# The end of a state-space layer, an attention layer and an expert layer: sums, key factors, probabilities and four banks

### What does this kernel compute?

```
x = layernorm(x + ssd(x))            # gated state-space layer; its output is scaled by
                                     # rsqrt(mean(yg * yg) + 1e-6) over 4096 features, then projected
x = layernorm(x + attention(x, ctx)) # 16 query heads, 4 key/value heads of 128; keys and queries are
                                     # RMS-normed and rotated; 512 keys: 256 of a context, 256 of x
                                     # probs = softmax(q k^T / sqrt(128)); attn = probs @ v; out = attn @ Wo
x = layernorm(x + moe(x))            # 8 experts, top 2, and a shared one (4 parts of 176), gated by a sigmoid:
                                     # out = sum_e share[e] * down_e(silu(gate_e x) * up_e x)
```

### Which lines change?

- The sum of squares is split: the products over the squares that GpSimd has added up come first, without a wait for the last pair, and those over the last pair follow. The context's first head is no longer projected ahead of them; three heads come before the turning of the normed x, the fourth behind it. The dummy products around that turning are gone.
- The own half of the transposed tokens is made by TensorE (products of x with the identity times the core's half mask) and copied by ScalarE; VectorE's own half of the untransposed tokens moves behind the attention loop.
- The first two groups of key and query factors keep their intermediate values in PSUM.
- Probabilities are scaled by ScalarE; VectorE makes the reciprocal alone.
- In the expert stage four PSUM banks take the gate and up products, turning and the down product stand three and four parts behind, and the sigmoid is made from an exponential, with the table for Silu brought in right behind it.

```diff
+def rsqrt_through_psum(v, link, out, half, part):
+    rsqrt_seed(v, link, out, half)
+    for _ in range(NEWTON):
+        link(v.scalar_tensor_tensor(out=part, in0=half, scalar=-1.0, in1=out, op0=ALU.mult, op1=ALU.mult))
+        link(v.tensor_tensor(part, part, out, ALU.mult))
+        link(v.scalar_tensor_tensor(out=out, in0=part, scalar=1.5, in1=out, op0=ALU.add, op1=ALU.mult))
...
             def sum_squares():
+                def add(tile, first):
+                    for t in range(NT):
+                        for f in range(2):
+                            mm = pe.matmul(psum[:, BC, t:t + 1], tile[:, f, t * P:(t + 1) * P], sh.ones[:, 0:1],
+                                           start=first and t == 0 and f == 0, stop=not first and f == 1, skip_group_check=True)
+                    return mm
                 pe.wait_ge(sq_added, NPAIR)
+                add(sq_sum, True)
                 pe.wait_ge(sq_done, NPAIR)
-                parts = [tile[:, f] for tile in (sq_sum, sq[:, (NPAIR - 1) % 2]) for f in range(2)]
-                for t in range(NT):
-                    for n, part in enumerate(parts):
-                        mm = pe.matmul(psum[:, BC, t:t + 1], part[:, t * P:(t + 1) * P], sh.ones[:, 0:1], start=n == 0, stop=n == len(parts) - 1)
-                mm.then_inc(sum_mm, 1)
+                add(sq[:, (NPAIR - 1) % 2], False).then_inc(sum_mm, 1)
...
                 if i == NPAIR + 1:
-                    context.tensor(pe, range(HEADS_FIRST))
                     sum_squares()
...
-            context.tensor(pe, range(HEADS_FIRST, KVH))
-            norm.tensor(pe, busy=(6, 8), spare=BC)
+            context.tensor(pe, range(HEADS_TURNED))
+            norm.tensor(pe)
...
+            def turn_own():
+                pe.wait_ge(came.normed, NT)
+                pe.wait_ge(sh.half_ident_made, 1)
+                for c in range(KC):
+                    for t in range(NT):
+                        mm = pe.matmul(psum[:, OWN, c * P:(c + 1) * P], x.tok[:, t, c * P:(c + 1) * P], sh.half_ident[:, t, :],
+                                       start=t == 0, stop=t == NT - 1)
+                mm.then_inc(own_mm, 1)
+            turn_own()
+            sh.context.tensor(pe, range(HEADS_TURNED, KVH))
...
+            def scale_probs(n):
+                act.wait_ge(inv_done, n + 1)
+                act.activation(prob[:, n % 2, :], prob[:, n % 2, :], ACT.Copy, scale=inv[:, n % 2:n % 2 + 1]).then_inc(scaled, 1)
...
-            sh.bring_in(act, ACT.Exp)
+            act.wait_ge(own_mm, 1)
+            act.activation(own.feat[:, :, :].rearrange("p c n -> p (c n)"), psum[:, OWN, 0:KC * P], ACT.Copy).then_inc(own_ready, 1)
+            sh.context.scalar(act, range(HEADS_READ, KVH))
...
+                if 0 <= n + 1 < QH:
+                    scale_probs(n + 1)
...
+                if end <= 2:
+                    half, part = (psum[:, SCORE + 1, k * NS:(k + 1) * NS] for k in range(2))
+                    link.wait()
+                    v.wait_ge(ctx_parts_done, KVH)
+                    link(v.tensor_scalar(half, flat(ms), 0.5 / HD, 0.5e-6, ALU.mult, ALU.add))
+                    rsqrt_through_psum(v, link, flat(rs), half, part)
+                    v.tensor_scalar(q_scale[:, first, :], rs[:, first, KT:NS], HD ** -0.5, None, ALU.mult).then_inc(factors_done, 1)
+                    return
...
-            take_own()
-            for g in range(KVH):
+            rotate_ctx(0)
+            came.split(v)
+            for g in range(1, KVH):
                 rotate_ctx(g)
...
-        GU, TURN, OUT, ROUTE = 0, 2, 4, 5
+        RING = 4
+        GU, TURN, OUT, ROUTE = 0, RING, RING + 2, RING + 3
...
-            act.activation(share[:, NE:NV], logit[:, NE:NE + 1].broadcast_to([P, NSH]), ACT.Sigmoid).then_inc(r_act, 1)
+            act.wait_ge(turned_over, 1)
+            act.activation(share[:, NE:NV], minus_gate[:, 0:1].broadcast_to([P, NSH]), ACT.Exp).then_inc(r_act, 1)
+            sh.bring_in(act, ACT.Silu)
```

More of the change, by code:

```diff
@@ L191, in __init__ @@
         self.ones = sb("ones", [P, P])
+        self.half_ident_made = self.sem("half_ident_made")
         self.stats = sb("stats", [P, NT, 6])
@@ L195, in __init__ @@
         self.rs_tmp = sb("rs_tmp", [P, 2, 16])
-        self.looked_at = sb("looked_at", [P, 1])
+        self.looked_at, self.looks = sb("looked_at", [P, 16]), 0
         self.psum = ctx.enter_context(nc.psum_tensor("psum", [P, 8, 512], F32))
@@ L202, in bring_in @@
     def bring_in(self, act, function):
-        act.activation(self.looked_at[:, :], self.ones[:, 0:1], function)
+        act.activation(self.looked_at[:, self.looks:self.looks + 1], self.ones[:, 0:1], function)
+        self.looks = self.looks + 1
     def keep_clock(self, pe, bank, products):
@@ L217, with __init__ @@
 class PostNorm:
-    def __init__(self, sh, tag, x, banks, parts=False, order=(0, 1)):
-        self.sh, self.x, self.banks, self.parts, self.order = sh, x, banks, parts, order[0:x.n]
+    def __init__(self, sh, tag, x, banks, order=(0, 1)):
+        self.sh, self.x, self.banks, self.order = sh, x, banks, order[0:x.n]
         self.y_ready = sh.sem(f"{tag}_y_ready")
@@ L241, in normalise, with split @@
         v.tensor_scalar(tok[:, t, :], tok[:, t, :], self.sh.mean_var[:, t, 0:1], rstd, ALU.subtract, ALU.mult).then_inc(self.normed, 1)
+    def split(self, v):
+        for t in range(self.x.n):
+            part = (slice(None), slice(None), slice(t * P, (t + 1) * P))
+            v.wait_ge(self.x_feat_ready, t + 1)
+            v.tensor_copy(self.x.hi[part], self.x.feat[part]).then_inc(self.hi_ready, 1)
+            v.wait_ge(self.hi_ready, t + 1)
+            v.tensor_tensor(self.x.lo[part], self.x.feat[part], self.x.hi[part], ALU.subtract).then_inc(self.lo_ready, 1)
     def vector(self, v, add=None, one_by_one=False):
@@ L262, in vector @@
             self.normalise(v, t, sh.rstd[:, t:t + 1])
[L263 to L268, removed]
     def tensor(self, pe, busy=(0, 0), spare=None):
@@ L965, in stage_token_experts @@
     sh.attention_late = ahead_attention(sh, sh.ctx)
+    sh.half_ident = sh.ctx.enter_context(nc.sbuf_tensor("half_ident", [P, PAIR, P], F32))
     sh.ssd_ctx = ExitStack()
@@ L997, in _ @@
             ssd_constants(pool, sh.ssd, tri, const)
+            shape = [P, PAIR, P]
+            pool.tensor_tensor(sh.half_ident[:, :, :], sh.ident[:, :].unsqueeze(1).broadcast_to(shape),
+                               sh.half[:, :].unsqueeze(2).broadcast_to(shape), ALU.mult).then_inc(sh.half_ident_made, 1)
             sh.rope.tables(pool)
@@ L1306, in tensor, with scalar @@
             project_kv(pe, self.sh, self.BANK + g, self.sh.attention.ctx_parts, g).then_inc(self.mm, 1)
-    def scalar(self, act):
-        for g in range(KVH):
+    def scalar(self, act, heads):
+        for g in heads:
             act.wait_ge(self.mm, g + 1)
@@ L1322 @@
 NPAIR = NF // 2
-HEADS_FIRST = 1
+HEADS_READ, HEADS_TURNED = 2, 3
 PH = 2 * HPT
@@ L1420, in stage_ssd @@
         conv, yg_done, seg_done, mat_done, v_link = (s("s_" + n) for n in ("conv", "yg_done", "seg_done", "mat_done", "v_link"))
-        norm = PostNorm(sh, "h", x, banks=(4, 5), parts=True)
-        context = ContextKV(sh, cum_rows[:, 0].rearrange("p t n h -> p (t n h)"))
+        norm = PostNorm(sh, "h", x, banks=(4, 5))
+        context = sh.context = ContextKV(sh, cum_rows[:, 0].rearrange("p t n h -> p (t n h)"))
         psum = sh.psum
@@ L1726, in step @@
                     act.activation(flat(sq[:, i % 2]), flat(yg[:, i % 2]), ACT.Square).then_inc(sq_done, 1)
+                if i == NPAIR:
+                    sh.bring_in(act, ACT.Exp)
                 if exists(0):
@@ L1764, in _ @@
             pipeline(NPAIR, step, 2)
-            context.scalar(act)
+            context.scalar(act, range(HEADS_READ))
             norm.scalar(act)
@@ L1986, in stage_attention @@
         s = sh.sem
-        (own_ready, x_mm, q_mm, kt_mm, qt_mm, s_mm, p_mm, pv_mm, wo_mm) = (s("a_" + n) for n in (
-            "own_ready", "x_mm", "q_mm", "kt_mm", "qt_mm", "s_mm", "p_mm", "pv_mm", "wo_mm"))
+        (own_mm, own_ready, x_mm, q_mm, kt_mm, qt_mm, s_mm, p_mm, pv_mm, wo_mm) = (s("a_" + n) for n in (
+            "own_mm", "own_ready", "x_mm", "q_mm", "kt_mm", "qt_mm", "s_mm", "p_mm", "pv_mm", "wo_mm"))
         (x_read, q_read, k_hi, q_hi, exp_done, p_turned, attn_read) = (s("a_" + n) for n in (
@@ L1992, in stage_attention @@
             "ctx_parts_done", "k_parts", "q_parts", "factors_done", "k_split", "q_split", "bias_done", "scaled", "v_link"))
-        k_sum, k_rot_done, q_rot_done = (s("a_" + n) for n in ("k_sum", "k_rot_done", "q_rot_done"))
+        k_sum, k_rot_done, q_rot_done, inv_done = (s("a_" + n) for n in ("k_sum", "k_rot_done", "q_rot_done", "inv_done"))
         psum = sh.psum
-        CTX, X, Q = ContextKV.BANK, 4, 6
+        CTX, X, Q, OWN = ContextKV.BANK, 4, 6, 7
         SCORE, K_TURN, Q_TURN, TURN, OUT, PV = 0, 2, 3, 4, 5, 6
@@ L2030, in norm_keys @@
```

(67 more changed lines are left out.)

### What does the profiler show before the change?

How to read it: one execution, slowest core, us unless ns; L and a number is a source line. 1 busy time by engine, 2 the same in 40 slices (tenths; PEclk the granted TensorE clock), 3 DMA queues, 4 the chain that set the end, 5 groups by cost and what they waited for, 6 DMA issues and landing times. The chain is left out here.

```text
span 439.2 us, 6870 instructions; the slowest of 8 cores (428.1 to 439.2 us)
## 1 busy us (share of the span) xinstructions
PE 380.1 (87%) x2336; PEld 295.5 (67%) x2336; DVE 300.8 (68%) x790; ACT 234.1 (53%) x530; POOL 183.2 (42%) x156
## 2 busy tenths in 40 slices
PE   7949787977798588799999999999999569997993
PEld 5623322666586467687888898888885469976772
DVE  2599999889665828996886877654379895635112
ACT  3898877021202077647688589575156546743220
POOL 0089999644100034867875956731105340000000
PEclk9969999999555598788888888888799998999897
DMA  6699100049500055212557364330049610000000
GB/s 160 217 243 324 31 0 1 1 98 319 180 3 2 0 153 145 92 51 46 127 138 147 84 156 96 114 80 25 1 122 302 148 24 1 1 0 1 0 0 13
DMA packets 28023, 40.06 MB, mean 91 GB/s; under 512 B 16092, under 2 KB 18044, under 8 KB 26877
## 3 DMA queue, kind: packets, MB, share of 16 engines
q1 hardware_dynamic: 27989, 39.62, 33.4%
HBM read 37.83 MB, written 0.21 MB: 87 GB/s over the span
## 5 line engine op out<-in xcount | busy, mean ns | idle before, releaser
L1854 DVE SCALAR_TENSOR_TENSOR s_acc<-psum,s_conv,s_acc 128x255 f32<-128x255 f32 (+2 forms) x96 | 38.8, 474 | 18.5 <-ACT s_acc L1672 18.5
L397 POOL TENSOR_TENSOR m_drive<-m_dtu,m_b_all 128x1024 f32<-128x1024 f32 x15 | 36.2, 2423 | 21.6 <-DVE m_dtu L650 21.6
L526 PE MATMUL psum<-m_read,ident 128*128 128x512 f32 x64 | 33.3, 647 | 12.0 <-DVE m_read L674 12.0
L1605 PE MATMUL psum<-s_ring_out,s_yg 128*128 128x256 f32 x128 | 37.3, 445 | 1.0 <-DVE s_yg L1909 1.0
L663 DVE TENSOR_TENSOR_SCAN m_state<-psum,m_drive 128x1024 f32<-128x1024 f32 x16 | 36.5, 2283 | 0.6 <-ACT psum L592 0.6
L592 ACT ACTIVATE psum<-m_dt,m_a 128x255 f32<-128x255 f32 x64 | 26.6, 462 | 9.7 <-DVE m_state L663 9.7
L1605 PEld LDWEIGHTS psum<-s_ring_out,s_yg 128*128 128x128 f32 x128 | 27.6, 224 | 5.8 <-issue 1.6
L526 PEld LDWEIGHTS psum<-m_read,ident 128*128 128x128 f32 x64 | 11.4, 197 | 26.9 <-DVE m_read L674 17.8
L1523 PE MATMUL psum<-x_feat,s_ring_in 128*128 128x256 f32 x96 | 28.4, 449 | 0.0
L1672 ACT ACTIVATE s_acc<-psum,s_conv 128x256 f32<-128x256 f32 x32 | 16.3, 559 | 19.2 <-PE psum L158 12.5
L211 PE MATMUL psum<-ones 128*128 128x128 f32 x138 | 20.8, 314 | 6.2 <-DVEq L1262 5.0
(11 more groups left out here) (378 smaller groups left out, 1088.7 us busy)
## 6 DMA issues: line engine op xcount, KB each, us to landing
s_ring_in<-in_s_w_in SPq DMA_DIRECT2D x32, 256.0 KB, 3.9
x_w_gu<-in_x_w_gu SPq DMA_DIRECT2D x1, 4224.0 KB
s_ring_out<-in_s_w_out SPq DMA_DIRECT2D x16, 256.0 KB, 4.3
x_w_dn<-in_x_w_dn SPq DMA_DIRECT2D x1, 2112.0 KB
f_d_w<-in_f_d_w SPq DMA_DIRECT2D x2, 1024.0 KB, 10.6
m_b_all<-m_bc_dram SPq DMA_DIRECT2D x4, 512.0 KB, 6.9
s_w_bc<-in_s_w_bc SPq DMA_DIRECT2D x1, 2048.0 KB, 9.8
a_w_q<-in_a_w_q SPq DMA_DIRECT2D x1, 2048.0 KB, 15.3
```

What stands on the lines that cost most here:

```text
L397: return eng.tensor_tensor(drive[:, n % SLOTS, :, :], dtu[:, :, :], b_all[:, n, :].unsqueeze(1).broadcast_to([P, MC, TOK]), ALU.mult)
L526: mm = pe.matmul(psum[:, Y + h, :], sh.ident[:, :], read[:, n % 2, part, :].rearrange("p m n -> p (m n)"), start=False, stop=n == MS - 1, ...
L1605: mm = pe.matmul(bank(OUT)[:, t, :], yg[:, i % 2, f, t * P:(t + 1) * P], w_out[:, i % RING_OUT, f, :], start=i == 0 and t == 0 and f == 0, ...
L1854: ins = v.scalar_tensor_tensor(out=dst[:, f, back:SEQ], in0=bank(b)[:, f, 0:SEQ - back], scalar=k.conv[:, row, SK - 1 - back:SK - back], i ...
```

### How long did it take before?

| what | before |
|---|---|
| median of 3 runs | 443.5 us (441.84 to 444.21) |
| profiled execution: time | 440.85 us |
| profiled execution: span of the slowest core | 439.2 us |
| TensorE busy, products | 380.1 us (87%) |
| VectorE busy | 300.8 us (68%) |
| ScalarE busy | 234.1 us (53%) |
| GpSimd busy | 183.2 us (42%) |
| granted clock of that core, mean | 0.852 |

### Faster or slower?

Faster: a run takes 2.8% less time than it did.

On the chip of the profile above the changed kernel takes 430.18 us (median of 7 runs, 429.15 to 430.9), beside 441.89 us for the kernel before in the same comparison (7 runs). The ratio is 0.9721, with a 95% interval of 0.9694 to 0.9749: faster by 2.8%, some 12 us.

The account below looks back on a forecast made before the run. Bounds taken: a TensorE–VectorE path before first scores, full VectorE in first heads, TensorE's router wait in the expert stage. Gains of 5.4, 3 and 3 us sum to 11.4, shaded to 10.5: 433.0 us, between 428.5 and 437.5.

Parts of the forecast that it names:

- the three places: End of the state-space stage to first scores, 5.4 us; first attention heads, about 3 us; expert stage, 3 us.
- the shading: Over the whole kernel: the summed gain of 11.4 us cut to 10.5 us, since hand-overs usually return some.
- end of the state-space stage: Before the first scores: last output starts about 1.4 us earlier, and 1.34 us of dummy products fall away.
- own half less the fourth context head: Before the first query: VectorE's own half leaves the path, 1.6 us; fourth context head and ScalarE's reads cost 0.9 us.
- key factors: Before the first scores: two seeds of 1.23 us wait for GpSimd; about 0.2 us through PSUM, 2.0 us for both.
- scaling: First heads: moving it off full VectorE frees half a microsecond a head and shortens idle time; about 3 us over six.
- banks: Expert stage: with four, TensorE works through its 2.18 us router wait and the clock should not fall after; 3 us.
- the strongest way to the other side: Attention heads: ScalarE becomes the limit, stretching each of 16 by 0.8 us; about 445 us; slower overall given 0.03.

### Why was the prediction right, and where its terms were off?

The forecast was 433.0 us with a range of 428.5 to 437.5 us, by a sum of 11.4 us shaded to 10.5. Measured were 430.18 us, 11.7 us below the kernel before in the same comparison. Direction, size and the three places were right. Nothing of the sum was given back in total, so the shading was not needed. By the medians of the first chip's cores the terms measured 3.1 us for 2.7 (end of the state-space stage), 0.2 us for 0.7 (own half less the fourth context head), 2.5 us for 2.0 (key factors), 3.3 us for 3 (scaling) and 2.4 us for 3 (banks): 11.5 us in all. That the misses cancel is luck, and so is part of the sizes, since they hang on how many cores lost clock in the execution that was traced.

**The main cause** is that TensorE waits less at the start of attention's heads and of the expert stage, and that its clock no longer falls where that costs time: 20 to 24 us behind the first scores, and behind the wait for the router. It has two parts, each shown by undoing it alone on a second chip, where the whole change gives a ratio of 0.9772 to the kernel before. With the probabilities scaled by VectorE again the ratio was 0.9884, so this part is worth 1.1% (about 4.9 us of 434). With two banks instead of four for the experts it was 0.9857, so the banks are worth 0.85% (about 3.7 us). Together that is the larger part of the some 10 us there. On the first chip, for which the forecast was made, these two stretches gave 5.7 of the 11.5 us in the median. The other half, 5.8 us, came before the first scores: 3.1 us from the last gated product to the split of x (VectorE's division of x into a high and a low part), 0.2 us to the first query rotation, and 2.5 us from there to the scores. How much each part of the change gave of that half was shown by undoing it on the second chip alone, where it was less. From the slowest core before to the slowest after, which set the two profiled spans (439.2 and 427.6 us), the two stretches gave 8.2 us and the way before them 5.0 us; 1.6 us of these 13.2 are missing in the spans, because the slowest core of after came that much later to the last gated product.

**The scaling of the probabilities** by ScalarE instead of VectorE: forecast 3 us, half a microsecond a head on a full VectorE over six heads, with the clock. From the first scores to the router it took 56.2 us before, or 57.9 us on cores whose clock fell; after it took 53.8 us on all. So it was 2.4 or 4.1 us, and with VectorE scaling again 1.9 or 3.5 us came back on the second chip. The mechanism was right. The clock's share, 1.6 us where it fell, is almost as large as the work's. That TensorE keeps its pace in the later heads was right too: a scaling takes ScalarE 0.72 us where 0.70 us was counted as room, it has 9.47 of 10 us there, and the strongest way to the other side, ScalarE as the limit, did not come about. It came close.

The Trainium skill's page Perfetto Trace Analysis, section Optimizing Scalar/DVE Operations, says that offloading work from a saturated VectorE to ScalarE may make sense; the traces agree: in the second ten microseconds behind the first scores VectorE was busy for 9.38 us before, and for 7.27 us after.

**The four banks**: forecast 3 us, the wait of 2.18 us and some clock. The stretch from the first router product to the last norm's statistics was 30.9 us, or 32.6 us where the clock fell, and is 28.5 us: 2.4 or 4.1 us. With two banks TensorE waited 2.05 us again, and on one of the six cores that fell was granted 0.60 for 4 us behind the wait. One of ScalarE's two table loads of 1.28 us also left this stage. The forecast did not count it, rightly: without it but with two banks the old times were back (30.8 us, or 32.5 us where the clock fell).

**The key factors through PSUM**: forecast 2.0 us, from reading a seed of 1.23 us as waiting for GpSimd. With SBUF operands again the two seeds took 1.27 and 1.20 us, and each ended 0.03 us after an addition of GpSimd; through PSUM they take 0.17 us, with an addition running beside them. On the first chip the path from the first query rotation to the first scores fell by 2.5 us (11.73 to 9.24). On the second the difference between SBUF and PSUM was only 1.7 us in the median (11.69 against 10.0), because TensorE, granted 0.81 to 0.90 there, became the limit, and the time hardly followed (0.9791 against 0.9772).

The Trainium skill's page SBUF — State Buffer, section Who interferes with whom, states that VectorE and GpSimd share a port pair that one holds for a whole instruction, while the other is blocked. The trace agrees: the seeds end with GpSimd's additions. That a PSUM operand keeps an instruction off the pair is stated by the Trainium skill's page VectorE: DVE Perf Modes, section Why PSUM operands drop a tier, in so far as a PSUM operand leaves it no mode that needs both ports; the 0.17 us agree.

**The own half by TensorE is the step that failed.** The forecast put VectorE's 1.6 us on the path, and took 0.9 us off for the fourth context head: 0.7 us. The interval from the split of x to the first query rotation fell by 0.2 us (5.25 to 5.04), although one key rotation of VectorE's (0.7 us) had been moved ahead of it as well. With the own half back on VectorE it was 4.71 us, shorter still, and the time was not told apart from the changed kernel's (0.9787 against 0.9772). On VectorE alone the 1.6 us were on the path: it had no gap there before. But the query rotation also needs ScalarE's squares of the projected queries, and those need TensorE; that chain is nearly as long, and VectorE waits 0.90 us for it even with the own half on it. A chain of waits shows which wait ended last before, not the one that stands right behind it.

**The end of the state-space stage**: forecast 2.7 us, 1.4 us by the earlier sums and 1.3 us by the dummy products. With that part put back on the second chip the stretch to the split of x took 13.0 us, beside 11.06 us on four cores and 12.2 to 12.5 us on the other four. So the term is 1.9 us where the clock stays up, and 0.5 to 0.8 us where it falls after the change alone. The mis-sized terms are both: at full clock the last output starts 0.96 us earlier and not 1.4 (2.32 against 3.28 us behind the last gated product), and the turning of x gains another 0.97 us and not 1.3. And the clock had been left out: the context head ahead of the sums also fills ScalarE's squaring with TensorE's work. With the old end all eight cores of that run kept full clock, and the last output took 1.83 us; without it four of eight fell, and a fallen core's output took 3.17 us. That the head is what held the clock up is not shown, since the sums in one piece came back with it. It is no sure protection: before the change, on the first chip, six cores that had been granted 0.81 fell there to between 0.52 and 0.66 with the head in place. They took 15.4 to 15.6 us where the two cores at full clock took 13.0, and so the stretch shrank by 3.1 us in the median on that chip, from 15.4 to 12.3 us.

Undone one at a time, in the three stretches on the second chip (medians), the parts cost 3.9 us (banks), 3.5 us (scaling), 0.9 us (factors), 1.3 us (end of the state-space stage) and -0.4 us (own half). They add up to 9.2 us, beside the some 10 us of the whole there.

What stays open is why the whole is worth some 12 us on one chip and some 10 us on the other. In the changed kernel two stretches run 0.8 and 0.4 us longer on the second, at a lower granted clock in the first of them, but the kernel before was not profiled there.

### What carries over to other kernels?

Before work is moved off an engine, follow the second chain into the same instruction, too: the move can win no more than the time by which that chain ends sooner. Here 1.6 us of moved work won next to nothing, while half a microsecond per head on a truly full engine won 2.4 to 4.1 us. A wait of some 2 us of TensorE can cost more than itself, since the products behind it may be granted 0.6 of the clock for 4 us; here filling the wait of 2.18 us with work that has to be done anyway (more banks) was worth 2.4 us, and 4.1 us on the cores that had fallen. And a filler that looks like it stands in the way may be holding up the clock: look at the granted clock behind it, on all cores, before it is moved.

### What did the runs show of the hardware?

- A tiny VectorE instruction (128x8, SBUF to SBUF) took 1.19 to 1.28 us beside a GpSimd addition of 1.27 us, 0.17 us beside one with PSUM operands, and 0.17 us from SBUF (128x16) with GpSimd idle. A chain of such instructions went at the same pace in PSUM, about 0.2 us each, as in SBUF.
- Behind 16 one-column products with a wait of 0.28 to 0.38 us between their two halves, the last output of the state-space stage ran at a granted clock of 0.55 to 0.59 on six cores of one execution (3.2 to 3.5 us), at 0.81 on one (2.4 us) and at 1.00 on one (2.0 us). With a head's 128x256 products in the place of the wait all eight cores of a run on the second chip stayed at 1.00; before the change, on the first chip, two of eight did, and the six that had been at 0.81 fell to between 0.52 and 0.66.
- A fall of the clock can cost nothing: after the change one core of the first chip fell to 0.50 in the first ten microseconds of the heads, where VectorE was busy for 9.27 of 10 us, and took 53.78 us to the router; the seven that stayed at 1.00 took 53.78 to 53.82 us.
- The same kernel was granted 1.00 on all eight cores of one chip and 0.81 to 0.90 on those of another between the first query rotation and the first scores, and took 9.24 us there against 9.33 to 10.34 us.
